# Two-layer graph attention and a mixture of experts on one core: edge weights over 16 of 32 destinations, shorter count visits, row norms split between start-up and projection loop

**Profiler page.** How to read it: one execution, slowest core, us unless ns; L and a number is a source line. 1 busy time by engine, 2 the same in 40 slices (tenths; PEclk the granted TensorE clock), 3 DMA queues, 4 the chain that set the end, 5 groups by cost and what they waited for, 6 DMA issues and landing times.

```text
span 1511.4 us, 21633 instructions
## 1 busy us (share of the span) xinstructions
PE 1263.5 (84%) x6282; PEld 960.1 (64%) x6283; DVE 916.8 (61%) x2570; ACT 670.1 (44%) x1758; POOL 785.2 (52%) x680
## 2 busy tenths in 40 slices
PE   0667699897988998956888887886589999999997
PEld 0446455454644554535767776774479999999997
DVE  6569899889989989743467646757822222222222
ACT  0247666555755676733333323332033434434432
POOL 3600488675756677016666666660335454454543
PEclk9889899998999999976999989998589999999999
DMA  7002633642363374024365545443122533323221
GB/s 230 5 5 86 183 90 89 157 105 65 104 162 90 97 179 136 19 101 135 98 182 169 175 127 165 144 123 109 14 82 35 147 77 56 92 35 92 36 37 27
DMA packets 127699, 153.43 MB, mean 102 GB/s; under 512 B 59155, under 2 KB 105216, under 8 KB 127624
## 3 DMA queue, kind: packets, MB, share of 16 engines
q0 software_dynamic: 35392, 75.46, 21.4%
q1 hardware_dynamic: 90128, 75.72, 16.5%
q10 hardware_dynamic: 2104, 1.38, 0.4%
HBM read 118.61 MB, written 34.66 MB: 101 GB/s over the span
## 4 chain that ended last, share of the span: by engine, by line
PE 47%; DVE 24%; issue 11%; another core or an unknown queue 6%; DMA 5%; ACT 4%; ACTq 1%; POOL 1%; POOLq 0%; DVEq 0%; SPq 0%
PE bank L1376 10%; PE bank L1384 9%; PE bank L1258 9%; PE bank L1209 6%; PE bank L1330 5%; DVE ring_a L1816 4%; DMA out_x<-ring_a,si 3%; DVE ohk L1557 3%; DVE ohs L1554 2%; PE bank L1118 2%; ACT ring_a L992 1%; DVE hit L1721 1%; PE bank L1241 1%; ACT ring_a L1068 1%
## 5 line engine op out<-in xcount | busy, mean ns | idle before, releaser
L751 POOL DMA_INDIRECT arena<-rows,idx_e x385 | 436.4, 1134 | 273.8 <-issue 89.3
L1258 PE MATMUL bank<-ring_a,slots 128*65 128x384 f32 (+1 forms) x1000 | 347.5, 461 | 50.5 <-DVE ring_a L1816 45.0
L1258 PEld LDWEIGHTS bank<-ring_a,slots 128*65 128x65 f32 x1000 | 137.8, 143 | 181.2 <-issue 100.7
L992 ACT ACTIVATE ring_a<-vbb,slots 128x384 f32<-128x384 f32 (+1 forms) x500 | 243.8, 562 | 15.6 <-DMA vbb<-v_rows 12.7
L1330 PE MATMUL bank<-h2t,ring_a 128*128 128x257 f32 x650 | 178.1, 411 | 33.2 <-issue 23.9
L1816 DVE SCALAR_TENSOR_TENSOR ring_a<-ring_a,arena 128x1536 f32<-128x1536 f32 (+1 forms) x125 | 192.3, 1539 | 17.5 <-ACT ring_a L992 13.8
L1089 ACT ACTIVATE ring_a<-bank,cols 128x128 f32<-128x128 f32 x432 | 128.7, 371 | 159.8 <-PE bank L1376 159.6
L1209 PE MATMUL bank<-arena,ring_a 128*128 128x257 f32 (+1 forms) x770 | 192.3, 399 | 3.7 <-issue 3.1
L1209 PEld LDWEIGHTS bank<-arena,ring_a 128*128 128x128 f32 x770 | 154.8, 202 | 39.7 <-issue 10.3
L1330 PEld LDWEIGHTS bank<-h2t,ring_a 128*128 128x128 f32 x650 | 127.1, 204 | 58.5 <-issue 32.2
L802 POOL DMA_INDIRECT gs<-gates,gk x54 | 51.3, 950 | 154.2 <-DVE gk L1968 148.5
(11 more groups left out here) (278 smaller groups left out, 1714.0 us busy)
## 6 DMA issues: line engine op xcount, KB each, us to landing
counts_all<-arena SPq DMA_DIRECT2D x13, 800.0 KB
arena<-counts_all SPq DMA_DIRECT2D x13, 800.0 KB
arena<-in_L_ffn_W SPq DMA_DIRECT2D x8, 1024.0 KB
arena<-rows,idx_e POOLq DMA_INDIRECT x385
XB<-general_sums SPq DMA_DIRECT2D x38, 130.0 KB
vbb<-in_L_ffn_W SPq DMA_DIRECT2D x4, 1024.0 KB
spare<-in_L_ffn_W SPq DMA_DIRECT2D x4, 1024.0 KB
rows<-slots SPq DMA_DIRECT2D x25, 132.0 KB, 1.7
```

Source lines behind the costliest of these rows:

```text
L751: pool.indirect_dma_start(to[:, k, 0:width], None, table, bass.IndirectOffsetOnAxis(idx_e[:, m * PAIR + k:m * PAIR + k + 1], 0)).then_inc( ...
L992: ins = act.activation(S1[q % SLOTS1][:, h * k * P:(h + 1) * k * P].rearrange("p (t n) -> p t n", n=P), vb1[:, 0:k, h, :], ACT.Copy, scale ...
L1258: pe.matmul(bank[h][0:CH + 1, 0:w_], slots[:, s, h * (CH + 1):(h + 1) * (CH + 1)], S1[q % SLOTS1][:, h * w_:(h + 1) * w_], start=(s == 0), ...
```

**Starting point.**

- median of three executions: 1507.97 us
- the profiled execution: 1513.1 us, span 1511.4 us
- mean granted clock of TensorE: 0.927 of full speed
- start-up: 0 to 46 us
- projection loop, flags: 46 to 95, to 111.1
- block 0 with the opening of block 1: 111.1 to 173.1
- blocks 1, 2, 3, 4: 121.0, 135.0, 129.1, 95.5 us
- rest of layer 1, layer 2, experts: 653.7 to 1511.4

**Task.**

```python
# layer 1 (heads = 4, ch = 64) and layer 2 (heads = 1, ch = 256); xn is x with its row norm
h = (xn @ W).reshape(n, heads, ch)
es, ed = (h * a_src).sum(-1), (h * a_dst).sum(-1)
e = leaky_relu(es[src] + ed[dst], 0.2)
w = exp(e - segment_max(e, dst)[dst])
alpha = w / segment_sum(w, dst)[dst]
out = segment_sum(h[src] * alpha[:, :, None], dst) + b
# then a mixture of 8 experts (256 -> 1024 -> 256), two experts a row
```

**Change tried.**

1. The three visits of a window are ordered 1, 0, 2. The first writes all 16 destinations of each of the 25 groups, the second destinations 0 to 10, the third 9 to 15, so tables and matmuls have 400, 275 and 175 columns.
2. In layer 1 each of the five visits of a pair weighs 16 of the 32 destinations, from a start that moves by 6. The three VectorE operations have 320 columns. The weights stay in a zeroed layout from which PE reads 128 columns at a shifted start. The destination factors are stored in this slanted form and loaded for two pairs at a time (`half_tile_rows`, 23 loads).
3. New operations set `bad` if an edge falls outside these destinations.
4. Before the loop only chunks 0 and 1 are normed, chunk 0 refined and layer 1's score columns made. The rest, the last check of the edge list and `unpack_pairs` are in the loop.
5. The packed edges are written by GpSimd's queue.
6. PE's spreading of block 0's factors, ScalarE's copy of it and the transpose of the factors stand ahead of the flag.

```diff
+PLACE_OF = (1, 0, 2)
+REACH = ((0, WIN), (0, 11), (9, WIN))
+SPANW, SLANT, FIRST_D = 16, 6, -2
+TOP_D = SLANT * 4 + FIRST_D
...
-            sp.wait_ge(s_pk, 1)
-            sp.dma_start(escr[0:ROWS * P, :].rearrange("(p j) o -> p (j o)", p=P), pk[:, :]).then_inc(s_scr, 16)
...
-            for t in EDGE_TILES:
-                sp.dma_start(v_pairs[t - ND].rearrange("w h d -> h w d"),
+            for m in range(PAIR):
+                sp.dma_start(v_pairs[:, :, :, m, :].rearrange("t h w d -> (t h) w d"),
...
+            def half_tile_rows(c):
+                if c >= 2:
+                    sp.wait_ge(s_pw, 2 * c - 2)
...
+                for c in range(2, (PAIRS + 1) // 2):
+                    if q == PAIR1[2 * c - 3]:
+                        half_tile_rows(c)
...
+            pool.wait_ge(s_pk, 1)
+            pool.dma_start(escr[0:ROWS * P, :].rearrange("(p j) o -> p (j o)", p=P), pk[:, :]).then_inc(s_scr, 16)
...
-            pool.memset(ring_a[:, W_AT:W_AT + 2 * W_PAIR], 0.0).then_inc(s_wz, 1)
+            pool.memset(ring_a[:, W_AT:W_END], 0.0).then_inc(s_wz, 1)
...
+            for t in range(B1[0][1]):
+                act.wait_ge(s_vb, t + 1)
+                act.activation(vb1[:, t, :, :], bank[7][:, :].rearrange("p (h n) -> p h n", h=HEADS), ACT.Copy).then_inc(s_vbs, 1)
             act.wait_ge(s_fl, 1)
...
-                pe.matmul(bank_of(("window", w))[:, 0:KEYS], ohs[:, w % 4, v, :], ohk[:, u % 8, :], start=(v == 0), stop=(v == VISITS - 1)).then_inc(s_vis, 1)
+                lo, hi = REACH[v]
+                pe.matmul(bank_of(("window", w))[:, 0:KEYS].rearrange("p (h d) -> p h d", d=WIN)[:, :, lo:hi], ohs[:, w % 4, v, :],
+                          ohk[:, u % 8, 0:NT * (hi - lo)].rearrange("p (h d) -> p h d", h=NT), start=(v == 0), stop=(v == VISITS - 1)).then_inc(s_vis, 1)
...
-                pair(p, W1T, lambda k: W1[p % 2][:, k, :], bank_of(("pair", p)), True, True)
+                pair(p, W1T, lambda m: W1C[p % 2][m], bank_of(("pair", p)), True, True)
...
+            chunk_stats(0)
+            chunk_stats(1)
+            chunk_refine(0)
             v.wait_ge(s_w, 16 * 10)
             score_columns(w1a, 0, HEADS)
-            score_columns(w2a, 1, 1)
...
+                lo, hi = REACH[k]
+                v.tensor_scalar(ohk[:, u % 8, 0:NT * (hi - lo)], iota_r[k][:, :], kk_s[:, k, w:w + 1], None, ALU.is_equal).then_inc(s_oh, 1)
 
             for n in range(NT + 3):
+                if n == 3:
+                    chunk_stats(2)
+                    chunk_refine(1)
+                if n == 7:
+                    chunk_stats(3)
+                    chunk_refine(2)
+                if n == 10:
+                    ffn_columns()
+                if n == 12:
+                    chunk_refine(3)
+                    last_edges()
+                if n == 20:
+                    score_columns(w2a, 1, 1)
...
+                if n == 24:
+                    unpack_pairs()
...
+                    v.tensor_tensor(hit[:, :].rearrange("p (e h d) -> p e h d", e=PAIR, h=HEADS),
+                                    place[:, :, :].unsqueeze(2).broadcast_to([P, PAIR, HEADS, SPANW]),
+                                    to.unsqueeze(3).broadcast_to([P, PAIR, HEADS, SPANW]), ALU.is_equal)
...
-                    if q == 3:
-                        unpack_pairs()
```

More of the change, by code:

```diff
@@ L306, in build @@
         iota_k = sb("iota_k", [P, KEYS], f16)
+        iota_r = [iota_k] + [sb(f"iota_r{k}", [P, NT * (hi - lo)], f16) for k, (lo, hi) in enumerate(REACH) if k]
         wbase = sb("wbase", [P, WCOLS])
@@ L379, in build @@
         S2 = [ring_a[:, k * 256:(k + 1) * 256] for k in range(SLOTS2)]
-        W1 = [ring_a[:, W_AT + k * W_PAIR:W_AT + (k + 1) * W_PAIR].rearrange("p (e c) -> p e c", c=P) for k in range(2)]
+        w1_at = [W_AT + GAPW + k * (W_PAIR + GAPW) for k in range(2)]
+        W1 = [ring_a[:, a:a + W_PAIR].rearrange("p (g c) -> p g c", c=PW)[:, :, 0:SPANW] for a in w1_at]
+        W1C = [[ring_a[:, a + m * (P + SLANT) - TOP_D:a + m * (P + SLANT) - TOP_D + P] for m in range(PAIR)] for a in w1_at]
         W2 = [ring_a[:, W2_AT + k * W_PAIR:W2_AT + (k + 1) * W_PAIR].rearrange("p (e c) -> p e c", c=P) for k in range(P // PW)]
         vb1 = vbb[:, 0:1536].rearrange("p (t h n) -> p t h n", h=HEADS, n=P)
-        ve1 = [vbb[:, 1536 + k * 512:1536 + (k + 1) * 512] for k in range(2)]
+        ve1 = [vbb[:, 1536 + k * 640:1536 + (k + 1) * 640].rearrange("p (h w e d) -> p h w e d", h=HEADS, w=2, e=PAIR) for k in range(2)]
         vb2 = [vbb[:, k * 256:(k + 1) * 256] for k in range(2)]
@@ L555, in leave, with slanted @@
                 self.i = None
+        def slanted(a, at, dims):
+            return bass.AP(a.tensor, a.offset + at, [list(a.ap[0])] + dims)
         def after(eng, sem_, value):
@@ L865, in keys_out, with chunk_root @@
                     act.activation(dst_e[:, :].rearrange("p (w v) -> p w v", v=PAIR), b, ACT.Copy).then_inc(s_lk, 1)
-            for c in range(4):
+            def chunk_root(c):
                 root_of(slice(XCHUNKS[c], XCHUNKS[c + 1]), c + 1)
+            chunk_root(0)
+            chunk_root(1)
             done = 0
             for n in range(NT + 2):
+                if n in (3, 6):
+                    chunk_root(n // 3 + 1)
                 if n < NT:
@@ L1124, in keys_T @@
                     for v in range(GROUP_V[g]):
-                        ins = pe.transpose(bank[k][:, v * n:(v + 1) * n], f[0:n, v * P:(v + 1) * P], ident[0:n, 0:n])
+                        c = GROUP_V[g] - 1 - v if g else PLACE_OF[v]
+                        ins = pe.transpose(bank[k][:, c * n:(c + 1) * n], f[0:n, v * P:(v + 1) * P], ident[0:n, 0:n])
                 ins.then_inc(s_ut, 1)
@@ L1174, in _ @@
             extremes(0, HEADS)
+            pe.wait_ge(s_ex, 1)
+            for t in range(B1[0][1]):
+                after(pe, s_vbs, t)
+                for h in range(HEADS):
+                    ins = pe.matmul(bank[7][:, h * P:(h + 1) * P], v1[:, t, h:h + 1].broadcast_to([P, P]), ident[:, :], start=True, stop=True)
+                ins.then_inc(s_vb, 1)
             pe.wait_ge(s_fl, 1)
+            pe.transpose(bank[6][0:NT * HEADS, 0:P], v1[:, :, :].rearrange("p t h -> p (t h)"), ident[:, :]).then_inc(s_vT, 1)
             bad1 = pe.value_load(flags[0:1, 0:1], min_val=0, max_val=1)
@@ L1196, in _ @@
                 general_layer(0, HEADS, lambda s, h: slots[:, s, h * (CH + 1):(h + 1) * (CH + 1)], CH + 1)
[L1199 to L1205, removed]
             def pair(n, width, weights_of, sums, start, stop):
@@ L1444, in _ @@
             v.sem_inc(s_rows, 1)
+            before, past = -FIRST_D, TOP_D + SPANW - PW
+            v.memset(place[:, PAIR - 1, 0:before], -1.0e6)
+            v.memset(place[:, 0, SPANW - past:SPANW], -1.0e6)
+            for m in range(PAIR):
+                at, lo, hi = 1 + TOP_D - m * SLANT, before if m == PAIR - 1 else 0, SPANW if m else SPANW - past
+                v.tensor_copy(place[:, m, lo:hi], iota_w[:, at + lo:at + hi])
+            for k, (lo, hi) in enumerate(REACH):
+                if k:
+                    v.tensor_copy(iota_r[k][:, :].rearrange("p (h d) -> p h d", h=NT), iota_k[:, :].rearrange("p (h d) -> p h d", d=WIN)[:, :, lo:hi])
             for g, n in enumerate(GROUP_N):
@@ L1495, in inverse_roots, with chunk_stats @@
                 link(v.tensor_tensor(rt2[:, tiles], rt2[:, tiles], ry2[:, 0, tiles], ALU.mult))
-            for c in range(4):
+            def chunk_stats(c):
                 v.wait_ge(s_x[c], 16)
```

98 lines of the change are left out of this document (53 added, 45 removed).

**After the run.** Faster: a run takes 2.7% less time than it did.

The changed kernel takes 1468.22 us (median of ten executions, 1457.86 to 1475.84) against 1509.01 us (1503.49 to 1513.57) of the kernel before: ratio 0.9725, 95% interval 0.9694 to 0.9756, 40.8 us less. The forecast was 1460, with 1445 to 1472 for its own outcome and 1427 to 1488 as the whole range. The profiled execution has a span of 1459.9 us against 1511.4, 51.5 less; it is one of the kernel's quicker ones.

What follows compares the result with a forecast made beforehand. TensorE was taken as the bound in blocks 1 to 4, VectorE 3% behind. Terms -8 - 4 - 4.2 - 11 - 22 = -49.2 from the profiled 1513.1 give 1463.9, a median of 1458.8, called 1460 after gathers; range 1427 to 1488.

Steps and rivals of the forecast that it cites:

- its own outcome: Whole kernel: the forecast case of 1445 to 1472 us, given a chance of 0.57.
- Startup: Before the projection loop: moving norms into it brings the first normalised tile 19.5 us earlier, at 26.5.
- Loop: Projection loop: about two thirds of some 17.5 us of moved VectorE work shows, +11.4 us after cheaper visits.
- The bound on the clock: Projection loop: all 25 tiles at 1.2 GHz would cost up to another 8 us beyond the 17.5.
- Rows ahead of the flag: Before the first head: spreading block 0's destination rows in TensorE's idle time before the flag gives -4 us (-2 to -5).
- Block 0: Block 0: moving out pair unpacking saves 2.0 us and shorter one-hots 2.2, together -4.2 us.
- Blocks 1 to 4: Layer 1's steady stretches: -11 us from TensorE's shorter visits and -22 from fewer waits and clock losses, -33 together.
- The waits: Blocks 1 to 4: halved VectorE operations cut TensorE's waits for VectorE by 16 us and for ScalarE by 4.
- The visits: Blocks 1 to 4: visits shrink in proportion to columns, 0.115 and 0.073 us; 72 windows give -11 us.
- Handshakes: Rival, blocks 1 to 4: waits are order, not throughput, so only -11 of -33 comes; 1481 us, chance 0.22.
- The rival that all waits vanish: Blocks 1 to 4: VectorE's and half of ScalarE's waits go, clock stays up; 1431 us, chance 0.18.
- General path: Rival: the new checks' flags fire and send the kernel down the general build; some 13,800 us, chance 0.03.

Runs made afterwards that it cites:

- all norms first: Changed kernel with all four chunks of row norms, both score tables and the last edge-list check ahead of the projection loop again; 1466.28 us, ratio 0.9748.
- the second profile: Changed kernel run once more without an edit; median 1463.44 us, ratio 0.9699.
- narrow pairs: Alone: changed kernel with every visit of counts at 400 columns again, pair weights still over 16 destinations; 1469.99 us, ratio 0.9775.
- wide pairs: Changed kernel with layer 1's pair weights over 32 destinations again (640 columns, 12 broadcast loads); 1489.36 us, ratio 0.9887.
- the later session: Unaltered changed kernel measured again against the kernel before: 1463.44 against 1508.91 us.
- spreading the work: VectorE's other projection-loop work spread over the tiles, on the changed kernel with pair unpacking split and block 1's rows loaded early; 1458.76 us, ratio 0.9696.
- a start 3 to 5 us later: Three of four norm chunks ahead of the loop: on the changed kernel 1467.86 us; with split unpacking and early block 1 rows too, 1465.62 us.

**Why the prediction was right, and where its steps were off.**

**Startup.** The first normalised tile was forecast at 26.5 and came at 27.32; 19.5 us earlier was 18.7. The terms added up to 26.8, which I rounded down. The first statistics began at 16.04 instead of 16.8, and VectorE then waited 1.70 us for ScalarE's root, which I had not counted.

**Loop.** +11.4 was forecast and +11.6 measured, but the working behind it was wrong. I took it that two thirds of VectorE's moved work would show and priced the clock only as a bound. The comparison with all norms first shows 16.7 us for moving the norms, that is all of the 11.0 us of work and 5.7 more. What hid this in the sum is that the loop with all norms first is itself 39.9 long, 5.1 shorter than before. Its clock is 0.91 instead of 0.85, which is 6.8 - 3.6 = 3.2 us, and its visits are shorter. So the norms in the loop bought 0.3 to 3.2 us, not 8. Against the kernel before, VectorE's busy time in the loop rose by 37.29 - 25.78 = 11.5 us, as much as the loop, and its idle time stayed at 19.2 and 19.3 (21.5 in the second profile). In sum nothing was covered. The forecast of two thirds of 17.5 came out because less of that work stood between the first and last transpose; another 10.86 - 6.92 = 3.9 fell behind the last one. That is luck. The bound on the clock was wrong too: 25 tiles at half of 2.4 GHz take up to 25 x 2.9 = 72.5 us, 27 more than the loop of 45.0, not 8. No run tested it, as the loop's mean clock stayed at 0.85.

**Rows ahead of the flag.** -4 was forecast. From VectorE's writing of the flag to the first head it took 111.08 - 100.58 = 10.5 us before and 104.33 - 98.60 = 5.7 after: -4.8. It doesn't appear in the stage table, because the unpacking at tile 24, with its check, costs 4.9 in the same stretch. That cost is the step that failed: I counted it with the loop's other pieces under a cover of three tiles, where only one tile was left, and took from block 0 the 2.0 it saves. So the first head came at 104.3 and 107.2, not near 98 (the terms gave 111.1 - 12 = 99.1).

**Block 0.** -4.2 forecast, -3.7 measured, with the step of 2.02 as worked out. The odd one-hots kept their speed: 0.28 and 0.27 alone, where a slow operation would take 0.44 and 0.34 by the prediction's estimate. These rows agree with the rule of the Trainium skill, "Vector Engine (DVE) Microarchitecture Reference", section 5.1, that an odd outermost dimension is allowed in the two-port modes when source and destination match in it.

**Blocks 1 to 4.** -33 forecast, -35.9 measured, and 109.9, 125.6, 117.8 and 91.4 stand against 111, 125, 119 and 92. That the sum came so near is partly luck. In the prediction's own terms the 35.9 are 19.3 of TensorE's idle time (40.6 to 21.3; forecast 16 + 4), 8.4 of the clock's loss (15.6 to 7.2; forecast 2) and 8.2 of TensorE's work at full speed (424.4 to 416.2; forecast 11). The waits were sized well. The visits were oversized: a visit doesn't shrink in proportion, 0.13 and 0.10 instead of 0.115 and 0.073, so a window saves 0.11 and 72 windows 7.9 by these rows, not 11. The clock made up for it, and with the same operations its loss ranged from 6 to 14 us, so another profile of the changed kernel could have shown 2 to 10 us there. The experiments agree: with the clock's loss taken off, narrow pairs are worth 19.1 alone and 23.3 on top of the short visits, and both edits 27.5, where the forecast without its clock term was 31. VectorE's price of 0.484 was met (0.482).

**Handshakes.** That rival kept the waits. The waits for VectorE, without the opening of block 1, went from 24.7 to 10.9, and with wide pairs back to 26.4: they were VectorE's throughput for the most part. The rival that all waits vanish falls by the remaining 21.3 us of idle time. The gathers, 1.31 us each instead of 1.36, became no bound in block 1 (109.9 against 111 forecast with their share):

```profile
L772 POOL DMA_INDIRECT arena<-rows,idx_e x148 | 193.4, 1307 | 69.8 <-PE bank L1236 35.6 <-issue 34.1
```

Half of their idle time there (column after the mean) is waiting for TensorE to free a buffer.

**General path.** It was not taken; the first head follows the flag in 5.7 us.

**The sum.** -49.2 was forecast against the profiled execution, and -51.5 came, of which 5.1 fell in code that no edit touches; without that, -46.4. Two steps erred in opposite ways: start, loop and flag gave -6.8 where -12 was forecast, blocks 1 to 4 gave 2.9 more than forecast, which the clock's share alone explains. The medians gave -40.8 and, in the later session, -45.5, against 1508 - 1460 = 48: right in range and in its main cause, short by 2.5 to 7.2 us. In the eleven profiles of the changed kernel and its variants the untouched rest ranged from 848.9 to 859.6 us and the loop of one and the same kernel differed by 2.3 and 5.3. One profile on either side says a difference of stages to a few us, no better.

**What to carry to other kernels.**

Halving the operations of an engine that is only 3% behind the bound can be worth more than shortening the bound: price both in the stage, and expect the two edits not to add. Before booking a gain in such a stretch, take the clock's loss off both sides. Work moved into a loop is not covered because the engine has idle time there: here VectorE's idle time stayed as it was and the loop grew by all the added work. A piece at the last tile cost 4.9 us; cut to the size of the waits there, it gave 3.4 of them back. An earlier start of a loop is worth what the loop then does with it: look at its clock and at its waits without a releaser before booking the gain.

**What the runs showed of the hardware that was not expected.**

After the early start VectorE waited for TensorE well past the modelled end of the matmul it needed: in the changed kernel until 44.22, where that end is 37.57 us. Waits that the trace puts to no engine ("remote") add up to 2.3 to 10.3 us in the loop of all ten profiles that start it between 26 and 33 us. With all norms first, from 47.8 on, there is none; the kernel before has 6.3 us in three, none over 2.4. In the changed kernel the granted clock reads 1.00 until about 41 us, then 0.50 until about 58. ScalarE, the other reader, sees the same lateness:

```profile
39.22 0.38 ACT L900 ACTIVATE xnT<-bank 128x256 f32<-128x256 f32 x1 [2.88 <-PE bank L1161]
...
46.38 0.38 ACT L900 ACTIVATE xnT<-bank 128x256 f32<-128x256 f32 x1 [1.50 <-PE bank L1161]
```

The transposes of tiles 4 and 5 that it copies have modelled ends of 35.81 and 37.88 us. So TensorE's results came late for both readers in that stretch; it was not VectorE's reading that was slow. Neither spreading the work nor a start 3 to 5 us later removed the wait. Why TensorE's results came late was not found; whether its pace, the supply of its instructions or something else is behind it is open.
